# Head operands of an attention stage copied inside SBUF, without the way through DRAM

### Which function is being tuned?

```python
def _self_attention(x, wq, bq, wk, bk, wv, bv, wo, bo):
    b, s, d = x.shape
    q = ((x @ wq + bq) * HEAD_DIM ** (-0.5)).reshape(b, s, N_HEADS, HEAD_DIM)
    k = (x @ wk + bk).reshape(b, s, N_HEADS, HEAD_DIM)
    v = (x @ wv + bv).reshape(b, s, N_HEADS, HEAD_DIM)
    scores = jnp.einsum('bqhd,bkhd->bhqk', q, k)
    p = jax.nn.softmax(scores, axis=-1)
    o = jnp.einsum('bhqk,bkhd->bqhd', p, v).reshape(b, s, d)
    return o @ wo + bo
```

### Which lines change?

The parts of q and k stay in SBUF through the attention, and each head's operands are copied from there. Head 0 is copied in the operand stage, piece by piece as each chunk is ready (`first_loaded`), head 1 at the start of the attention, and head 2 in its first two units. GpSimd fills buffer 0 in the operand stage, after the first norm's scales, and buffers 1 and 2 in units 0 and 1 of the attention; its work on x1 and z moves to units 2 and 3. The weights of experts 0 and 1, `wo` and `bo` are loaded in the operand stage, and the experts' weights are split there too. The sum of z and `bo` moves from VectorE, where it was one operation after the last maxima, to GpSimd, one tile in each of units 16 to 31. Stores and gathers of the last units change their order.

```diff
@@ -729,18 +729,37 @@
         self.neg_parts = sb("neg_parts", [P, SQUARE], F32R)
-    def fill(self, pool, link, ident):
+        self.part = {n: sb("part_" + n, [P, PARTS, L], F32R) for n in "qk"}
+        self.first_loaded = [ctx.enter_context(nc.semaphore(f"so_first_loaded{c}")) for c in range(CHUNK)]
+        self.loaded = [ctx.enter_context(nc.semaphore(f"so_loaded{b}")) for b in range(G)]
+        self.filled = ctx.enter_context(nc.semaphore("so_filled"))
+    def fill(self, pool, link, b):
+        for op in (self.q[b], self.k[b]):
+            for at in (ROWS, MAX_AT + ROWS):
+                link(pool.memset(op[at:at + TILE_ROWS - ROWS, :].bitcast(F32), 0.0))
+        link(pool.memset(self.k[b][ROWS:ROWS + PARTS, :].bitcast(F32), 1.0))
+        pool.nop().then_inc(self.filled, 1)
+    def fill_values(self, pool, link):
         for b in range(G):
-            for op in (self.q[b], self.k[b]):
-                for at in (ROWS, MAX_AT + ROWS):
-                    link(pool.memset(op[at:at + TILE_ROWS - ROWS, :].bitcast(F32), 0.0))
-            link(pool.memset(self.k[b][ROWS:ROWS + PARTS, :].bitcast(F32), 1.0))
             link(pool.memset(self.v[b][:, :, :], 0.0))
             link(pool.memset(self.v[b][:, :, HD:2 * HD], 1.0))
-        link(pool.memset(self.neg_parts[:, :].bitcast(F32), 0.0))
+    def load(self, sp, name, h, at, cols, loaded):
+        rows = slice(HD * h, HD * (h + 1))
+        for half in range(PARTS):
+            to = at + PARTS * HD * half
+            if name == "k":
+                sp.dma_start(self.k[h % G][to:to + PARTS * HD, cols].bitcast(F32),
+                             self.part["k"][rows, :, cols].bitcast(F32)).then_inc(loaded, 16)
+            else:
+                q = self.part["q"][rows, half:half + 1, cols].bitcast(F32)
+                sp.dma_start(self.q[h % G][to:to + PARTS * HD, cols].bitcast(F32),
+                             q.to_broadcast([HD, PARTS, cols.stop - cols.start])).then_inc(loaded, 16)
@@ -795,7 +814,7 @@
         be1 = sb("be1", [P, 1])
-        part = {n: sb("part_" + n, [P, PARTS, L], F32R) for n in "qk"}
+        part = so.part
@@ -806,7 +825,8 @@
         lo_ready = sem("lo_ready")
-        stored = sem("parts_stored")
+        w_loaded = [sem(f"w_loaded{b}") for b in range(2)]
+        w_hi_ready = sem("w_hi_ready")
         col = lambda v: v.rearrange("(p o) -> p o", o=1)
@@ -826,19 +846,32 @@
                 sp.dma_start(dst, src).then_inc(loaded, 16)
+            for e in range(2):
+                ew.load(sp, a, e, e, w_loaded[e])
+            for dst, src in ho.loads(a):
+                sp.dma_start(dst, src).then_inc(ho.loaded, 16)
             for m, (n, name) in enumerate(names):
                 sp.wait_ge(lo_ready, m + 1)
-                sp.dma_start(scr[name].rearrange("h e a t -> (h e) a t")[:, :, cols(n)], part[name][:, :, cols(n)].bitcast(F32))\
-                  .then_inc(stored, 16)
-            sp.wait_ge(stored, 16 * len(names))
+                for at in (MAX_AT, 0):
+                    so.load(sp, name, 0, at, cols(n), so.first_loaded[n])
...
         def _(pool):
-            so.fill(pool, chain(pool, pool_chain), ident)
+            link = chain(pool, pool_chain)
+            pool.wait_ge(norm_y.scales_ready, 1)
+            so.fill(pool, link, 0)
+            so.fill_values(pool, link)
+            link(pool.memset(so.neg_parts[:, :].bitcast(F32), 0.0))
+            for e in range(2):
+                pool.wait_ge(w_hi_ready, e + 1)
+                ew.pool_lo(pool, e)
...
             norm_y.scalar_sqrt(act)
+            for e in range(2):
+                act.wait_ge(w_loaded[e], 32)
+                ew.scalar_hi(act, e).then_inc(w_hi_ready, 1)
             norm_12.scalar_sqrt(act)
@@ -951,9 +984,13 @@
         self.bo = sb("bo", [P, D])
-def attention(nc, a, x1, z, norm_y, norm_12, vs, so, ho, ew, scr):
+        self.loaded = ctx.enter_context(nc.semaphore("ho_loaded"))
+    def loads(self, a):
+        return [(self.wo[:, :], a["wo"]), (self.bo[:, :], bcast_rows(a["bo"], P))]
+def attention(nc, x1, z, norm_y, norm_12, vs, so, ho):
@@ -984,9 +1021,7 @@
-        z_ready = sem("z_ready")
         pool_chain = sem("pool_chain")
-        op_loaded = [sem(f"op_loaded{b}") for b in range(G)]
         score_ready = sem("score_ready")
@@ -1006,12 +1041,7 @@
-        ho_loaded = sem("ho_loaded")
-        w_loaded = [sem(f"w_loaded{b}") for b in range(2)]
-        w_hi_ready = sem("w_hi_ready")
-        ho_loads = [(ho.wo[:, :], a["wo"]), (ho.bo[:, :], bcast_rows(a["bo"], P))]
-        N_LOAD = 6
+        HALF_LOADS = 16 * 2 * PARTS
         BEFORE_OUT = 2
@@ -1026,22 +1056,10 @@
         def _(sp):
-            def load(h, part):
-                b = h % G
-                at = slice(0, ROWS) if part == 0 else slice(MAX_AT, MAX_AT + ROWS)
-                if part < 2:
-                    k = scr["k"][bass.ds(h, 1)].rearrange("o e c t -> (o e c) t")
-                    sp.dma_start(k_op[b][at, :].bitcast(F32),
-                                 k.rearrange("(o r) t -> o r t", o=1).to_broadcast([PARTS, PARTS * HD, L]))\
-                      .then_inc(op_loaded[b], 16)
-                else:
-                    for base in (0, MAX_AT):
-                        for a in range(PARTS):
-                            q = scr["q"][bass.ds(h, 1), :, a:a + 1].rearrange("o e a t -> (o e) a t")
-                            to = base + PARTS * HD * a
-                            sp.dma_start(q_op[b][to:to + PARTS * HD, :].bitcast(F32), q.to_broadcast([HD, PARTS, L]))\
-                              .then_inc(op_loaded[b], 16)
+            def load(h, name):
+                for at in (MAX_AT, 0):
+                    so.load(sp, name, h, at, slice(0, L), so.loaded[h % G])
@@ -1065,29 +1083,30 @@
-            for h in range(G):
-                for part in range(3):
-                    load(h, part)
-            for e in range(2):
-                ew.load(sp, a, e, e, w_loaded[e])
-            for dst, src in ho_loads:
-                sp.dma_start(dst, src).then_inc(ho_loaded, 16)
+            for name in "kq":
+                load(1, name)
             for u in range(N_UNIT):
                 neg_rows(u)
+                if u < 2:
+                    load(2, "kq"[u])
                 if u >= 3:
...
                     store(u - 6)
-                h, part = (u - CHUNK - 1) // CHUNK, (u - CHUNK - 1) % CHUNK
-                if h >= 0 and part < 3 and h + G < NH:
-                    if part == 0:
+                h, late = (u - CHUNK - 1) // CHUNK, (u - CHUNK - 1) % CHUNK
+                if h >= 0 and late < 2 and h + G < NH:
+                    if late == 0:
                         sp.wait_ge(score_ready, (h + 1) * NT * CHUNK)
-                    load(h + G, part)
-            for u in range(N_UNIT - 3, N_UNIT):
-                gather(u)
-                store(u - 3)
-            for u in range(N_UNIT - 3, N_UNIT):
-                store(u)
+                    load(h + G, "kq"[late])
+            store(N_UNIT - 6)
+            store(N_UNIT - 5)
+            gather(N_UNIT - 3)
+            store(N_UNIT - 4)
+            store(N_UNIT - 3)
+            gather(N_UNIT - 2)
+            store(N_UNIT - 2)
+            gather(N_UNIT - 1)
+            store(N_UNIT - 1)
             for b in range(2):
@@ -1129,17 +1148,21 @@
                 split_neg(u)
-                if u == 0:
+                if u < 2:
+                    pool.wait_ge(neg_ready, u + 1)
+                    so.fill(pool, link, u + 1)
+                    pool.wait_ge(so.filled, u + 2)
+                if u == 2:
                     for i in range(NT):
                         link(pool.tensor_scalar(x1[:, i, :], z[:, i, :], norm_y.shift[:, i:i + 1], None, ALU.add))
-                if u == 1:
+                if u == 3:
                     for i in range(NT):
...
                                                 norm_12.shift[:, 0, i:i + 1], ALU.mult, ALU.add))
-                    pool.nop().then_inc(z_ready, 1)
-                if u in (2, 3):
-                    pool.wait_ge(w_hi_ready, u - 1)
-                    ew.pool_lo(pool, u - 2)
+                if NT <= u < 2 * NT:
+                    if u == NT:
+                        pool.wait_ge(ho.loaded, 32)
+                    link(pool.tensor_tensor(z[:, u - NT, :], z[:, u - NT, :], ho.bo[:, :], ALU.add))
                 if u >= 5:
@@ -1170,9 +1193,6 @@
             act.nop().then_inc(exp_done, FREE_SCORE)
-            for e in range(2):
-                act.wait_ge(w_loaded[e], 32)
-                ew.scalar_hi(act, e).then_inc(w_hi_ready, 1)
             for n in range(N_STEP):
@@ -1219,10 +1239,6 @@
             turn_neg(N_UNIT - 1)
-            dve.wait_ge(ho_loaded, 16 * len(ho_loads))
-            dve.wait_ge(z_ready, 1)
-            dve.tensor_tensor(z[:, :, :], z[:, :, :],
-                              ho.bo[:, :].rearrange("p (o d) -> p o d", o=1).to_broadcast([P, NT, D]), ALU.add)
```

(16 more changed lines are left out.)

### What did one profiled run look like?

One profiled execution on the slowest core, in us unless ns is written; L12 is line 12 of the kernel. 1 busy time (PEld: TensorE's weight loads), 2 busy tenths in 40 slices (PEclk: granted clock), 3 DMA queues, 4 the chain that ended last, 5 costly groups with the idle time before them and its releaser, 6 DMA issues. The chain is left out here.

```text
span 1216.9 us, 17999 instructions
## 1 busy us (share of the span) xinstructions
PE 1060.8 (87%) x6124; PEld 577.4 (47%) x6124; DVE 984.4 (81%) x1354; ACT 832.8 (68%) x1538; POOL 212.2 (17%) x465
## 2 busy tenths in 40 slices
PE   4879993454999999999999999999999758999994
PEld 2679792321333333333333333333333246877773
DVE  5876668554999999999999999999999366777777
ACT  4642521204888888888888888888888636888874
POOL 1300004514211111111111111111111226111100
PEclk9899997755999999999999999999999968999998
DMA  6131110421011111111111111111100110321001
GB/s 145 72 77 67 36 37 9 153 87 41 11 30 40 41 51 29 40 47 35 40 40 49 34 40 43 44 32 41 50 14 14 25 39 8 127 99 52 34 35 35
DMA packets 65839, 59.11 MB, mean 49 GB/s; under 512 B 48651, under 2 KB 58931, under 8 KB 62003
## 3 DMA queue, kind: packets, MB, share of 16 engines
q1 hardware_dynamic: 62496, 56.87, 15.9%
q10 hardware_dynamic: 3228, 1.18, 0.6%
q0 software_dynamic: 32, 0.00, 0.0%
HBM read 38.69 MB, written 5.31 MB: 36 GB/s over the span
## 5 line engine op out<-in xcount | busy, mean ns | idle before, releaser
L1189 DVE TENSOR_REDUCE at_maxes<-ps_m 128x1 f32<-128x1024 f32 x512 | 604.4, 1211 | 71.1 <-PE ps_m L1251 66.1
L1163 ACT ACTIVATE at_prob<-ps_s 128x512 f32<-128x512 f32 x1024 | 528.6, 604 | 106.3 <-PE ps_s L1239 106.3
L1251 PE MATMUL ps_m<-so_k,so_q 64*128 64x512 f32 x1024 | 417.5, 475 | 26.1 <-DMA so_q<-scr_q 24.7
L1239 PE MATMUL ps_s<-so_q,so_k 64*128 64x512 f32 x1024 | 375.9, 447 | 34.0 <-DMA so_q<-at_neg_T 15.4
L1239 PEld LDWEIGHTS ps_s<-so_q,so_k 64*128 64x128 f32 x1024 | 170.9, 186 | 334.4 <-ACT at_prob L1163 305.3
L1267 PE MATMUL ps_o<-at_prob,so_v 128*32 128x512 f32 x2048 | 273.7, 607 | 0.0
L1251 PEld LDWEIGHTS ps_m<-so_k,so_q 64*128 64x128 f32 x1024 | 172.9, 189 | 72.7 <-DVE at_maxes L1189 38.5
L1106 POOL TENSOR_TENSOR so_neg_parts<-at_neg,at_zeros 128x4 fp32r<-128x4 f32 x64 | 13.0, 203 | 580.9 <-DVE at_neg L1195 580.9
L1600 ACT ACTIVATE ex_hid<-ps_h,ex_b_e 128x512 f32<-128x512 f32 x128 | 90.7, 709 | 32.6 <-PE ps_h L1778 30.1
L1601 ACT ACTIVATE ex_hid_hi<-ps_h,ex_b_e 128x512 fp32r<-128x512 f32 x128 | 91.3, 713 | 0.0
L1562 DVE TENSOR_TENSOR ex_hid_lo<-ex_hid,ex_hid_hi 128x512 fp32r<-128x512 f32 x112 | 84.2, 794 | 0.0
(11 more groups left out here) (256 smaller groups left out, 1174.5 us busy)
## 6 DMA issues: line engine op xcount, KB each, us to landing
so_k<-scr_k SPq DMA_DIRECT2D x32, 256.0 KB
so_q<-scr_q SPq DMA_DIRECT2D x64, 128.0 KB
at_groups<-at_o_out SPq DMA_DIRECT2D x256, 32.0 KB, 2.0
ex_gate_b<-scr_gate SPq DMA_DIRECT2D x8, 1024.0 KB, 4.7
ew_w<-in_L_ffn_w_dram SPq DMA_DIRECT2D x16, 256.0 KB, 4.0
so_q<-at_neg_T SPq DMA_DIRECT2D x256, 1.0 KB
hy_m_fwd<-in_c_fwd_dram SPq DMA_DIRECT2D x1, 2112.0 KB, 8.4
hy_m_inv_i<-in_c_inv_dram SPq DMA_DIRECT2D x1, 2112.0 KB, 8.1
```

The source lines that it names most:

```text
L1163: act.activation(prob[n % 3][:, BANK * j:BANK * (j + 1)], score_bank(n * CHUNK + j), ACT.Exp)\
L1189: dve.tensor_reduce(maxes[:, t % NT, half:half + 1], ps_m[:, half, :], AX.X, ALU.max).then_inc(max_done, 1)
L1239: pe.matmul(score_bank(at), k_op[b][0:TILE_ROWS, P * k:P * (k + 1)], q_op[b][0:TILE_ROWS, BANK * c:BANK * (c + 1)], start=True, stop=True)\
L1251: ins = pe.matmul(ps_m[:, c // 2, BANK * (c % 2):BANK * (c % 2 + 1)], q_op[h % G][rows, P * i:P * (i + 1)], k_op[h % G][rows, BANK * c:BAN ...
```

### What were the times without the change?

| | |
|---|---|
| median of 3 runs | 1218.16 us |
| lowest, highest | 1216.93, 1220.46 us |
| profiled execution's own time | 1218.69 us |
| its span in the trace | 1216.9 us |
| TensorE matmuls busy | 1060.8 us (87%) |
| VectorE busy | 984.4 us (81%) |
| ScalarE busy | 832.8 us (68%) |
| GpSimd busy | 212.2 us (17%) |
| DMA, mean | 49 GB/s |

### What was expected?

Where the change acts, transfers, not an engine, were taken to bound the kernel. The terms summed as 1218.2 - 24 (start) - 0.5 (tail) + 1 (ScalarE) = 1194.7 us; predicted 1194.5 us, range 1184 to 1207.

### Did it help?

| | before | after |
|---|---|---|
| median | 1217.55 us (4 runs) | 1310.3 us (4 runs) |
| lowest, highest | 1216.34, 1220.46 us | 1308.6, 1314.21 us |
| profiled execution's own time | 1218.69 us | 1310.68 us |
| its span in the trace | 1216.9 us | 1308.9 us |

The account below looks back on a forecast made before the run.

Parts of the forecast that it names:

- the loop keeps its pace: Steady attention loop: pace kept, as each head adds two issues, 1.3 us, on a queue that isn't full.
- The way to the other side: Loads from eight partitions slow, negated rows queued behind: 1 us at two loads for 15 heads, 1225 us; slower 0.04.
- The start: Attention's start: maxima about 10 us earlier, near 247; first score near 265 instead of 289.35, a gain of 24 us.
- The copies ahead of the rows: Before the first score: head 1's 1 MB of copies ahead in the queue cost perhaps 2 us more.
- The tail: After the attention: a normalization waited 6.69 us for a store behind the last gather; stores first gain about 0.5 us.
- ScalarE's weight copies: Ahead of the second normalization's root: a cost of 1 us set against the gains.

### Why was the prediction wrong?

**The main cause.** The changed kernel copies each head's operands out of eight neighbouring SBUF partitions, and such a read is slow: 48 GB/s with nothing else running, 52 GB/s in the kernel. A burst of 512 KB then holds the DMA engines for 10.7 us, as long as a whole unit of the attention (10.5 us). The small DMAs that bring the next unit's negated maxima stand behind it in the same queue, and the scores can't start without them. That happened at 26 loads, for 4.2 us each on average, 110 us in all. With nothing changed but the source partitions, four apart instead of neighbours (so that each head read other heads' values), the kernel took 1194.8 us instead of 1310.3. With heads 1 to 15 loaded from DRAM in the same pieces and at the same places of the queue it took 1204.6 us. With the slow copies kept, but half as much in one burst, it took 1200.3 us. Of the forms measured that read each head's own rows, this last is the fastest; before the change the kernel took 1217.6 us.

**The claim that the loop keeps its pace failed.** The prediction said that the steady loop keeps its pace, since each head adds two issues, 1.3 us, on a queue that isn't full. The time that the bytes themselves take had no term there, and neither had the wait of the rows behind them. The time from first to last score grew from 675.4 to 785.3 us. What was left out was the rate of the copies: 48 GB/s out of eight neighbours, against 100 GB/s out of DRAM into the same sort of 16 rows, each measured with nothing else running.

The Trainium skill, in "SBUF — State Buffer", section "Door 1: The DMA port swizzle", says that DMA bandwidth depends on how many of 16 ports the partitions reach, with four neighbours on one port, and gives 27.6 GB/s for partitions 0 to 3 and 104 GB/s for 0 to 15. The runs come near that: 24 GB/s out of four neighbours, 48 out of eight, 90 out of 16, and 92 out of eight that lie four apart. Partitions two apart were not tried, so that the groups are of four is not shown here by itself.

**The way to the other side was the right one, and far too cheap.** The prediction named it: slow copies out of eight partitions, with negated rows queueing behind them. It put 1 us on each of 30 loads, 1225 us; 26 loads stand in the loop, and each cost 4.2 us. What it charged was a guess: 512 KB at the measured rate are 10.7 us of queue in a loop whose unit is 10.5 us. Not all of the loss is waiting. Of the 110 us, 84.3 are idle time of TensorE, and 80.4 of these its 26 waits for the rows. The other 25.6 us are longer busy time for the same matmuls, as far as the profile's modelled ends of matmuls tell: behind a stop some of them run at the lower of the two clocks. In the 5 us from 338 on, behind a stop of 2.27 us, the mean granted clock was 0.66, and matmuls took 0.79 us instead of 0.49. From first to last score it was 0.93, where it was 0.99 before.

**The start was nearly right.** Maxima near 247 were forecast and began at 246.6. The first score was forecast near 265; it came at 269.3 in the changed kernel, where head 1's slow copies of 1 MB stood ahead of the rows, and at 263.1 with the source partitions spread. The copies ahead of the rows had been charged with 2 us and cost 6.2. Against the 24 us that the prediction gave, the first score came 20.0 us and 26.3 us earlier than before. These figures hold to some 1.5 us: with only the later loads split up, the maxima began at 245.1. So the sum, 1194.7 us, is near what the kernel takes without the slow reads (1194.8 us), partly by luck: a gain at the start that was 2 us too small, and 1 us charged to ScalarE that was not spent, met a loss at the tail that was forecast as a gain.

Somewhat under 1 us of the start's gain was in no term: from ScalarE's table load to the first part of q it took 23.1 us instead of 23.9. Two small VectorE operations of the norms took 1.79 and 1.81 us before, beside fills of GpSimd, and 0.17 and 0.55 us after, where the first fill waits for the first norm's scales and the second operation falls beside a fill of 0.53 us. No run changed this by itself.

**The tail was judged wrong.** Putting stores ahead of gathers was to give 0.5 us. From the last score to the output product it took 12.6 us before, and 14.5 or 14.6 us in the changed kernel and in all three variants of it. The queue near the end, first of the kernel before (last score at 964.7), then of the changed one (last score at 1054.6):

```profile
959.88 2.49 SPq L1059 DMA_DIRECT2D at_groups<-at_o_out  x4
962.41 0.67 SPq L1065 DMA_DIRECT2D ho_o_T<-at_o_n  x1
967.84 2.49 SPq L1059 DMA_DIRECT2D at_groups<-at_o_out  x4
970.37 4.98 SPq L1065 DMA_DIRECT2D ho_o_T<-at_o_n  x4
```

```profile
1054.02 2.55 SPq L1077 DMA_DIRECT2D at_groups<-at_o_out  x4
1059.97 0.68 SPq L1083 DMA_DIRECT2D ho_o_T<-at_o_n  x1
1060.69 2.47 SPq L1077 DMA_DIRECT2D at_groups<-at_o_out  x4
1066.56 0.68 SPq L1083 DMA_DIRECT2D ho_o_T<-at_o_n  x1
```

GpSimd no longer waits for a store behind the last gather, as it did for 6.69 us before. But the last gather now stands behind the store of the unit before it, and is issued 6.1 us after the last score instead of 3.1. A wait was moved from one side of the gather to the other, and the whole grew by 1.9 us. This is read from the traces; the old order was not put back by itself.

**ScalarE's weight copies cost nothing.** 1 us was set against them. They ended before the second norm's variance was there: ScalarE still idled 0.45 us for VectorE ahead of the root.

```profile
208.72 0.61 ACT L1460 ACTIVATE ew_w_hi<-ew_w 128x512 fp32r<-128x512 f32 x1
209.78 0.23 ACT L782 ACTIVATE norm_scale<-norm_scale 128x32 f32<-128x32 f32 x1 [0.45 <-DVE norm_scale L777]
```

### What carries over to other kernels?

Price a DMA by the rate at which its source and its destination partitions can be reached as well as by its issue and its bytes; a copy out of eight neighbouring SBUF partitions was half as fast here as the same copy out of DRAM (48 against 100 GB/s), and spreading the source rows over partitions gave the rate back. Then ask what small transfer stands behind the burst in the same queue, and compare the burst's duration with the loop's period: here a burst as long as the period (10.7 us against 10.5) stopped the loop, and half of it cost nothing. A dependency moved to free one waiter (stores ahead of gathers) has to be followed to the next one.

### What was not expected of the hardware?

The copies' rate went with the number of neighbouring source partitions: 24 GB/s for four, 48 for eight, 90 for 16, with eight rows 4 or 16 apart (92 and 86 GB/s) about as fast as 16 neighbours. The number of rows a copy reads did not decide it: eight rows gave 48 or 92. The share of time that the DMA engines show as busy doesn't tell either: it was 0.44 at 48 GB/s and 0.40 at 92 GB/s. These rates count the wait at the end of each group of copies; away from it the slow group moved 54 GB/s and the one with rows 4 apart 109, and in the attention a burst with rows 4 apart moved 131. What bounds the fast groups wasn't measured; all of them write into 16 neighbouring partitions.

A slow transfer is also seen where it is issued: behind it, four issues took 5.92 us of SyncE's time instead of 2.66.
